# The rotary exchange of even and odd partitions moves from DMA to a VectorE shuffle; gate and bias products are regrouped, and units are placed in other slots

**Profile.** The page is one execution under the profiler, slowest core; times in us unless marked ns, Lnnn a source line. Parts: engine busy times, 40 slices in busy tenths (PEclk is TensorE's granted clock), DMA queues, the critical chain, the costliest instruction groups (busy, mean ns, idle before and its releaser), DMA issues.

```text
span 3837.6 us, 88277 instructions
## 1 busy us (share of the span) xinstructions
PE 3547.3 (92%) x29120; PEld 2973.7 (77%) x29120; DVE 2232.2 (58%) x6569; ACT 2342.5 (61%) x6698; POOL 2126.6 (55%) x1928
## 2 busy tenths in 40 slices
PE   3899999999999999999999999999999999999998
PEld 3777787777787777887777787778777777877786
DVE  4466555565565665555655656556556556566564
ACT  4665666556666665666656666556656566565573
POOL 3555665556655556655556655566555566555661
PEclk9999999999999999999999999999999999999999
DMA  4000010000000000100000000001000000000000
GB/s 137 23 23 28 28 33 26 25 25 28 30 32 25 25 25 28 33 29 23 24 31 28 32 25 25 25 28 33 29 23 24 31 28 32 25 25 25 28 33 6
DMA packets 85758, 113.54 MB, mean 30 GB/s; under 512 B 16192, under 2 KB 49472, under 8 KB 85312
## 3 DMA queue, kind: packets, MB, share of 16 engines
q1 hardware_dynamic: 84608, 107.30, 8.2%
q10 hardware_dynamic: 704, 0.27, 0.0%
HBM read 32.03 MB, written 8.39 MB: 11 GB/s over the span
## 4 chain that ended last, share of the span: by engine, by line
PE 55%; POOL 17%; issue 14%; DVE 9%; ACT 3%; DMA 1%; POOLq 0%; DVEq 0%; ACTq 0%; SPq 0%
PE unit_ps L476 13%; PE unit_ps L486 9%; PE oT_ps L596 8%; POOL probs L1058 7%; PE pT_ps L579 7%; PE score_ps L563 6%; PE wo_ps L620 6%; POOL rope L1070 4%; POOL swap L1066 4%; PE unit_ps L464 4%; DVE neg_max L851 2%; PE unit_ps L495 1%; DVE xn L804 1%; DVE g_exp L837 1%; ACT probs L730 1%
## 5 line engine op out<-in xcount | busy, mean ns | idle before, releaser
L1058 POOL TENSOR_TENSOR probs<-probs,inv_sum 128x512 f32<-128x512 f32 x1024 | 1062.7, 1041 | 1082.5 <-DVE inv_sum L845 1081.2
L719 ACT ACTIVATE pT<-pT_ps 128x512 f32<-128x512 f32 x1024 | 603.0, 592 | 117.3 <-PE pT_ps L579 117.3
L730 ACT ACTIVATE probs<-score_ps,neg_max 128x256 f32<-128x256 f32 x1024 | 475.3, 473 | 309.5 <-DVE neg_max L851 309.5
L730 ACT ACTIVATE probs<-probs,neg_max 128x256 f32<-128x256 f32 x1024 | 509.3, 500 | 224.5 <-DVE probs L862 222.0
L579 PE MATMUL pT_ps<-ident,probs 128*128 128x128 f32 x4096 | 632.8, 281 | 13.4 <-POOL probs L1058 13.3
L579 PEld LDWEIGHTS pT_ps<-ident,probs 128*128 128x128 f32 x4096 | 453.2, 142 | 221.4 <-issue 185.8
L862 DVE TENSOR_SCALAR_CACHE_REDUCE probs<-score_ps,mask_add 128x256 f32<-128x256 f32 x1024 | 448.4, 480 | 249.4 <-PE pT_ps L579 132.4
L596 PE MATMUL oT_ps<-pT,v_sb 128*64 128x256 f32 x4096 | 560.1, 395 | 7.8 <-ACT pT L719 7.8
L476 PE MATMUL unit_ps<-xs_hi,w_lo 128*128 128x256 f32 x1536 | 471.3, 307 | 53.8 <-DVE xs_lo L868 46.9
L851 DVE TENSOR_REDUCE neg_max<-score_ps 128x2 f32<-128x512 f32 x512 | 327.2, 679 | 306.8 <-PE score_ps L563 306.8
L476 PE MATMUL unit_ps<-xs_hi,w_hi 128*128 128x256 f32 x1536 | 438.9, 286 | 0.0
(11 more groups left out here) (115 smaller groups left out, 8568.6 us busy)
## 6 DMA issues: line engine op xcount, KB each, us to landing
swap<-raw SPq DMA_DIRECT2D x512, 128.0 KB, 2.0
x_in<-dram_x SPq DMA_DIRECT2D x32, 256.0 KB, 3.0
xn<-dram_ctx SPq DMA_DIRECT2D x32, 256.0 KB, 2.9
layer_out<-x SPq DMA_DIRECT2D x32, 256.0 KB, 2.2
swap<-dram_bout SPq DMA_DIRECT2D x32, 128.0 KB, 3.1
probs<-dram_ckv SPq DMA_DIRECT2D x6, 256.0 KB, 3.9
probs<-dram_we SPq DMA_DIRECT2D x4, 256.0 KB, 3.8
pT<-dram_we SPq DMA_DIRECT2D x4, 256.0 KB, 3.8
```

What stands on the lines that cost most here:

```text
L719: nc.scalar.activation(flat(pT[:, s % 2, :, :]), pT_ps[s % 2][:], ACT.Copy).then_inc(pT_ready.sem, 1)
L730: last = nc.scalar.activation(dst, src, ACT.Exp, bias=neg_max[:, h % STATS, t:t + 1], scale=1.0 if h < H else -1.0, accum_out=row_sum[:, h ...
L1058: nc.gpsimd.tensor_tensor(weights, weights, inv.unsqueeze(2).to_broadcast([P, NT, T]), ALU.mult).then_inc(probs_ready.sem, 1)
```

**Old kernel.**

| what | value |
|---|---|
| time, median of 3 runs (range) | 3843.31 us (3839.14 to 3844.49) |
| the profiled execution's own time, and its span | 3839.38 us, 3837.6 us |
| TensorE matmuls (PE) | 3547.3 us busy, 92% |
| ScalarE (ACT) | 2342.5 us, 61% |
| VectorE (DVE) | 2232.2 us, 58% |
| GpSimd (POOL) | 2126.6 us, 55% |
| mean granted TensorE clock | 0.992 |
| chain that ended last | PE 55%, POOL 17%, issue 14%, DVE 9%, ACT 3%, DMA 1% |
| the two copies that exchange partitions | 512 DMA issues of 128 KB, 2.0 us to landing |

**Task.**

```python
def _rope(x, cos, sin):
    xe, xo = x[..., 0::2], x[..., 1::2]
    return jnp.stack([xe * cos - xo * sin, xe * sin + xo * cos], axis=-1).reshape(x.shape)
...
h = layernorm(x); q, k, v = split(h @ Wq), split(h @ Wk), split(h @ Wv)
x = x + merge(softmax(_rope(q) @ _rope(k).T / 8) @ v) @ Wo
h = layernorm(x); q, k, v = split(h @ cWq), *split(ctx @ cWkv)
x = x + merge(softmax(q @ k.T / 8 - (1 - mask) * 1e6) @ v) @ Wout + bout
h = layernorm(x); p = softmax(h @ Wg); top2 = normalised two largest of p
x = x + sum over the two experts e of top2[e] * (h @ We[e] + be[e])
```

**Modification.**

`raw`, ScalarE's copy and the swapping DMAs are removed. VectorE, after the cosine product, reads the same PSUM bank again with a shuffle that exchanges neighbouring partitions and writes `swap`; the bank is free after the shuffle. The factor 1/8 of q is folded into the self-attention weights at loading. The gate logits take the high and the low part of Wg side by side: 8 matmuls instead of 12 per element, and two more VectorE instructions add the halves. The bias product contracts over 64 rows, zero beyond 8, instead of 8, and stands ahead of the other work of its slot. Many units stand in other slots or are read LATE instead of NOW.

```diff
 UNITS = {
-    0: [("Q", 2, 0, NOW)],
-    1: [("V", 0, 0, NOW)],
-    2: [("K", 2, 0, LATE)],
-    3: [("V", 1, 0, LATE)],
-    4: [],
-    5: [("Q", 3, 0, LATE)],
-    6: [("V", 2, 0, NOW), ("L3", 0, -1, NOW)],
+    0: [("Q", 2, 0, LATE)],
+    1: [],
+    2: [("V", 0, 0, NOW), ("K", 2, 0, LATE)],
+    3: [],
+    4: [("Q", 3, 0, LATE)],
+    5: [("V", 1, 0, LATE)],
+    6: [("L3", 0, -1, NOW), ("K", 3, 0, LATE)],
     7: [("LG", 0, -1, NOW)],
-    8: [("K", 3, 0, LATE)],
+    8: [("V", 2, 0, NOW)],
     9: [("EX", 0, -1, LATE)],
-    10: [("EX", 1, -1, NOW), ("EX", 2, -1, LATE)],
-    11: [("V", 3, 0, NOW)],
+    10: [("EX", 1, -1, LATE), ("V", 3, 0, LATE)],
+    11: [],
     12: [],
-    13: [("K", 4, 0, NOW), ("GT", 0, -1, NOW)],
-    14: [("EX", 3, -1, LATE)],
-    15: [],
+    13: [("EX", 2, -1, LATE)],
+    14: [("EX", 3, -1, NOW)],
+    15: [("GT", 0, -1, LATE)],
     16: [],
-    17: [("EX", 4, -1, NOW)],
+    17: [("K", 4, 0, NOW), ("EX", 4, -1, LATE)],
     18: [("EX", 5, -1, NOW), ("K", 5, 0, NOW), ("V", 4, 0, LATE), ("EX", 6, -1, LATE), ("L2", 0, 0, LATE)],
     19: [("Q", 4, 0, NOW), ("EX", 7, -1, NOW)],
...
-    28: [("Q", 0, 1, NOW), ("K", 7, 0, LATE)],
-    29: [("V", 6, 0, LATE)],
-    30: [("K", 0, 1, LATE)],
+    28: [("Q", 0, 1, LATE)],
+    29: [("V", 6, 0, NOW)],
+    30: [("K", 7, 0, NOW), ("K", 0, 1, LATE)],
     31: [],
     32: [("Q", 1, 1, LATE)],
-    33: [("V", 7, 0, NOW)],
-    34: [("K", 1, 1, LATE)],
+    33: [],
+    34: [("V", 7, 0, NOW), ("K", 1, 1, LATE)],
     35: [],
 }
...
-    "context": 9,
-    "mask": 8,
+    "context": 10,
+    "mask": 7,
...
-    "projection first": [3, 7, 31],
+    "projection first": [7, 31, 35],
...
-                for i in range(2):
-                    sp.dma_start(swap[i::2], raw[1 - i::2]).then_inc(swapped.sem, 16)
...
-                        last = tile_product(ps[:, t * E:(t + 1) * E], t, wg_hi, wg_lo, 0, E)
+                        c0 = 2 * t * E
+                        for c in range(NC):
+                            tokens = slice(t * P, (t + 1) * P)
+                            nc.tensor.matmul(ps[:, c0:c0 + 2 * E], xf_hi[:, c, tokens], wg_both[:, c, :],
+                                             start=c == 0, stop=c == NC - 1, skip_group_check=True)
+                            last = nc.tensor.matmul(ps[:, c0:c0 + E], xf_lo[:, c, tokens], wg_both[:, c, 0:E],
+                                                    start=False, stop=c == NC - 1, skip_group_check=True)
...
+                    if bias_first(s) and exists(b, UNITS[s][0][2]):
+                        unit(b, s, 0, *UNITS[s][0][:3])
                     if meets_values(s) and s != AT["last values"][0]:
                         values(b, s)
...
-                    nc.scalar.activation(flat(raw[:]), ps, ACT.Copy,
-                                         scale=q_scale(g) if kind == "Q" else 1.0).then_inc(raw_ready.sem, 1)
...
-                dve.wait_ge(raw_ready.sem, raw_ready.at(b, off, n + 1))
+                projected = q_projected if kind == "Q" else k_projected
+                dve.wait_ge(projected.sem, projected.at(b, off, g + 1))
+
+                dve.wait_ge(roped.sem, roped.at(b, off, n))
                 cos = cos_sb[:].unsqueeze(1).to_broadcast([P, NC, T])
...
+                nc.vector.tensor_tensor(rope[:, n % 2, :, :], ps.rearrange("p (c t) -> p c t", c=NC), cos,
+                                        ALU.mult).then_inc(cos_done.sem, 1)
+                nc.vector.stream_shuffle(flat(swap[:]), ps, [i ^ 1 for i in range(32)]).then_inc(swapped.sem, 1)
...
+                    both = ps[:, 0:2 * NT * E].rearrange("p (t n) -> p t n", t=NT)
+                    nc.vector.tensor_copy(g_logit[:], both[:, :, 0:E]).then_inc(logits_read.sem, 1)
+                    dve.wait_ge(logits_read.sem, logits_read.at(b, off, 1))
+                    nc.vector.tensor_tensor(g_logit[:], both[:, :, E:2 * E], g_logit[:],
+                                            ALU.add).then_inc(logits_read.sem, 1)
```

More of the change, by code:

```diff
@@ L114 @@
     22: [],
-    23: [("V", 5, 0, NOW)],
+    23: [("V", 5, 0, LATE)],
     24: [("K", 6, 0, LATE)],
     25: [("Q", 6, 0, NOW)],
-    26: [("Q", 7, 0, NOW)],
+    26: [("Q", 7, 0, LATE)],
     27: [("L1", 0, 1, NOW)],
-    28: [("Q", 0, 1, NOW), ("K", 7, 0, LATE)],
-    29: [("V", 6, 0, LATE)],
-    30: [("K", 0, 1, LATE)],
+    28: [("Q", 0, 1, LATE)],
+    29: [("V", 6, 0, NOW)],
+    30: [("K", 7, 0, NOW), ("K", 0, 1, LATE)],
     31: [],
     32: [("Q", 1, 1, LATE)],
-    33: [("V", 7, 0, NOW)],
-    34: [("K", 1, 1, LATE)],
+    33: [],
+    34: [("V", 7, 0, NOW), ("K", 1, 1, LATE)],
     35: [],
 }
-TURN = 2
-SPLIT = 3
 FLAT = [u for s in range(SLOTS) for u in UNITS[s]]
@@ L147 @@
 AT = {
+    "turn": 2,
+    "split": 3,
     "statistics 3": 4,
@@ L161, with bias_first @@
     "residual 3": 3,
-    "projection first": [3, 7, 31],
+    "projection first": [7, 31, 35],
 }
+def bias_first(s):
+    return s % 2 == 0 and UNITS[s] and UNITS[s][0][0] == "BI"
 def layer(nc, x_d, ctx_d, mask_d, sq_d, sk_d, sv_d, so_d, cq_d, ckv_d, co_d, bout_d, wg_d, we_d,
@@ L190, in layer @@
         wg_f = sb("wg_f", [P, NC, E])
-        wg_hi = sb("wg_hi", [P, NC, E], F32R)
-        wg_lo = sb("wg_lo", [P, NC, E], F32R)
+        wg_both = sb("wg_both", [P, NC, 2 * E], F32R)
         cos_sb = sb("cos_sb", [P, T])
@@ L207, in layer @@
         swap = sb("swap", [P, NC, T])
-        raw = sb("raw", [P, NC, T])
-        be_sb = raw[0:E, 0, 0:D]
-        gatesT, bout_sb = swap[0:E, 0, 0:T], swap[:, 1, 0:D]
+        be_sb = rope[0:HD, 0, 0, 0:D]
+        gatesT, bout_sb = swap[0:HD, 0, 0:T], swap[:, 1, 0:D]
         q_both = sb("q_both", [P, 2, HG, T], F32R)
@@ L241, in layer @@
         g_val = sb("g_val", [P, NT, 2])
-        g_first = g_prob
+        g_first = g_logit = g_prob
         g_second = g_exp
@@ L267, in layer @@
         stored = Signal("stored", 1, 16)
-        swapped = Signal("swapped", 2 * NG, 32)
         be_loaded = Signal("be_loaded", 1, 16)
@@ L293, in layer @@
         v_ready = Signal("v_ready", 2 * NG)
-        raw_ready = Signal("raw_ready", 2 * NG)
         gate_exp = Signal("gate_exp", 1)
@@ L298, in layer @@
         cos_done = Signal("cos_done", 2 * NG)
+        swapped = Signal("swapped", 2 * NG)
         q_ready = Signal("q_ready", 2 * NG)
@@ L310, in layer @@
         gate_max = Signal("gate_max", 1)
+        logits_read = Signal("logits_read", 2)
         gate_step = Signal("gate_step", GATE_STEPS)
@@ L327, in read_signal @@
             if kind in ("Q", "K") and g < NG:
-                return cos_done, order_of(kind, g) + 1
+                return swapped, order_of(kind, g) + 1
             return {"V": (v_ready, g + 1), "Q": (q_ready, g + 1), "K": (k_ready, g + 1),
-                    "L1": (xs_ready, 1), "L2": (xs_ready, 2), "L3": (xf_ready, 1), "LG": (gate_exp, 1),
+                    "L1": (xs_ready, 1), "L2": (xs_ready, 2), "L3": (xf_ready, 1), "LG": (logits_read, 2),
                     "GT": (gatesT_ready, 1), "BI": (bias_added, 1), "EX": (expert_added, 2 * g + 2)}[kind]
@@ L353, in q_scale @@
         def q_scale(g):
-            return SCALE if g < NG else -SCALE
+            return 1.0 if g < NG else -SCALE
         def pieces(hi, lo):
@@ L374, in stage_list @@
                         src = w[c * P:(c + 1) * P, c0 + n * 512:c0 + (n + 1) * 512]
-                    out.append((src, w_hi[:, m, j * 512:(j + 1) * 512], w_lo[:, m, j * 512:(j + 1) * 512]))
+                    out.append((src, w_hi[:, m, j * 512:(j + 1) * 512], w_lo[:, m, j * 512:(j + 1) * 512],
+                                1.0 if m else SCALE))
             for c in range(NC):
@@ L378, in stage_list @@
                     src = we_d[2 * j:2 * j + 2, c * P:(c + 1) * P, :].rearrange("e p n -> p e n")
-                    out.append((src, we_hi[:, c, j * 512:(j + 1) * 512], we_lo[:, c, j * 512:(j + 1) * 512]))
+                    out.append((src, we_hi[:, c, j * 512:(j + 1) * 512], we_lo[:, c, j * 512:(j + 1) * 512], 1.0))
             return out
@@ L396, in _ @@
         def _(sp):
-            for j, (src, _, _) in enumerate(STAGES):
+            for j, (src, _, _, _) in enumerate(STAGES):
                 slot = j % len(stages)
@@ L424, in body @@
                     for kind, g, off, _ in UNITS[s]:
-                        if kind in ("Q", "K") and g < NG and exists(b, off):
-                            swap_halves(b, kind, g, off)
                         if kind == "K" and g == NG and exists(b, 0):
@@ L431, in body @@
                             if exists(b, -1):
+                                sp.wait_ge(q_ready.sem, q_ready.at(b, 0, NG))
                                 sp.dma_start(be_sb, be_d).then_inc(be_loaded.sem, 16)
                         if kind == "K" and g == NG and exists(b, -1) and not exists(b, 0):
+                            sp.wait_ge(q_ready.sem, q_ready.at(b, -1, NG))
                             sp.dma_start(be_sb, be_d).then_inc(be_loaded.sem, 16)
```

(37 more changed lines are left out.)

**Effect.** The edit saved 2.4% of the run time.

The changed kernel takes 3749.11 us (median of 4 runs, 3743.08 to 3755.07), against 3841.22 us before in the same session. The ratio is 0.9757, with a 95% interval of 0.9741 to 0.9774: faster by about 92 us.

What follows compares the result with a forecast made beforehand. The prediction took TensorE to bound the kernel, busy 3547 of 3838 us, so only its work and waits counted. Sum: 3843 - 45 (bank waits) - 14 (gate matmuls) + 5 (new waits) = 3789 us, range 3755 to 3828.

Steps and rivals of the forecast that it cites:

- TensorE's wait at the loop's back edge: Largest TensorE wait, 71.1 us in 29 times, listed under a low part of q: claimed to stay unchanged.
- 45 us for two waits for PSUM banks: TensorE's waits behind Q3's cosine product and at slot 10's second expert: 45 of 69.5 us counted as gained.
- TensorE's wait for the bank of Q3: Transposition behind Q3's cosine product waits 34.7 us; Q3 comes one slot earlier, so this was counted among the gains.
- The wait for the experts' bank: Second expert of slot 10 waits 34.8 us behind K3's product; K3 moves and the copy disappears, counted among the gains.
- The gate products save 14 us: TensorE's gate logits: four matmuls fewer per batch at 0.11 us each, 0.44 x 32 = 14 us less work.
- The shuffle costs 0.69 us and gives back 5 us: VectorE: 256 added shuffles at 0.69 us, 177 us in all, of which 5 us return as new TensorE waits.
- The strongest way to the other side: Shuffle takes some 1.4 us, delays row maxima and bank releases; about 3865 us; chance of slower by over 0.2%: 0.12.
- The bias products keep their number: TensorE's bias products: their number was claimed unchanged, with no term for them in the sum.

**Why the prediction was wrong in its size.**

The main cause of the gain: the shuffle takes a copy out of ScalarE's line, and only this makes the new slots pay. ScalarE works in order. On the old path it had to wait for a rotated product and copy it (0.6 us) before the softmax exponentials that stood behind. With the new slots alone the kernel took 3878 us, slower than before by 0.84%; with the shuffle and the new products in the old slots 3842 us, no change (ratio 0.9991, 0.9976 to 1.0005); with all of it 3749 us. Putting back nothing but ScalarE's wait and a copy that nobody reads brought the changed kernel from 3749 to 3869 us. In that run exponentials whose row maxima were ready at 1949.6 us, and for which ScalarE was free at 1950.52, began at 1951.90, behind the copy. The Trainium skill states the order ("PSUM — Partial Sum Buffer", the section on engine and sequencer instructions): "ScalarE/VectorE/GpSimdE queues are strict FIFO". This trace agrees, with these times.

The step that failed is a term of the sum put at zero. The prediction let TensorE's wait at the loop's back edge, the jump from the end of the loop's body to its start, stay at 71.1 us; it fell by 18.7 us. A second term was too large: 45 us for two waits for PSUM banks, of which 31.6 came. Point by point, in the profiled executions, whose span fell by 84.5 us:

- **TensorE's wait for the bank of Q3 (the fourth rotated q product) would go.** It did: 34.7 us before, none after. Moving Q3 alone one slot earlier in the old kernel also removes it, but then the scores wait 37.5 us longer for ScalarE, whose copy for Q3 stands ahead of exponentials; with a shorter wait for the experts' bank that kernel took about 28 us less. The prediction did not see that the old path had this price, and so took the gain for the slots' own.
- **The wait for the experts' bank would mostly go.** It did not: 34.8 us became 37.9. The prediction put it on the cosine product of K3 (the fourth rotated k product) and its wait for the copy. K3 did move, but the value projection that took the second place in slot 10 needs the same bank, behind the same expert additions; in the element looked at these stand behind the gate table and two row maxima on VectorE. So of the 45 us counted for both waits, 31.6 came.
- **The gate products save 14 us.** Right: 0.89 us instead of 1.34 per element, 14.4 us.
- **The wait at the loop's back edge would stay.** That it is the edge and not a low part of q was right: with the new slots alone the same wait carries the name "issue", 30 times. But it fell from 71.1 to 52.4 us, 18.7 us. The cause is one value projection, V7, moved between the last values and the last projection of the loop's body. With V7 alone moved back, the edge returned to its old length, and the whole rose by 51 us to 3800 us. The profiled executions differ by 47 us: 18 us of waits and 29 us of busy time, since the clock then fell to 1.2 GHz at each of the edges looked at.
- **The shuffle costs 0.69 us and gives back 5 us.** It takes 0.739 us. In the new slots it returns little: TensorE's wait for softmax weights grew by 6.8 us and the one for pT, their transposed form, fell by 5.7. In the old slots the wait for Q3's bank grew by 20 us. The strongest way to the other side, a shuffle of 1.4 us, did not come about.
- **The bias products keep their number, and so their cost.** They kept the number, but with the scores ahead of them they took 0.21 us less in one element, about 7 us over 32.

The sum is then 31.6 + 18.7 + 14.4 = 64.7 us, less about 1 us of small waits, and with the bias products about 71. Some 14 us of the 84.5 were not traced to a cause; nearly 12 of them are TensorE's busy time, and the granted clock does not explain them, since both kernels spend 65 us at the lower level. The too large term for the banks hid part of what was left out: without it the forecast would have been further off.

Of the 92 us of median time, then, taking the copy out is what turns the new slots from a loss into a gain, and V7's place is worth up to half. A row of the kernel before could have told the first: ScalarE stood idle for 79.0 us until products were there for its copies, with exponentials behind them.

How the edge works, as far as the traces show it: a 16 KB packet of instructions is fetched at each edge, and it starts a median of 2.88 us before the first scores in the kernel before, 2.82 us in the changed one and 2.89 us with V7 back. What differs is how much of this is covered by matmuls still running: 0.52, 1.13 and 0.52 us. With V7 in its new place the last projection's operand is ready 1.43 us early instead of just in time. Our reading, which fits these numbers and was not tested beyond moving V7, is that TensorE's instruction stream then runs further ahead of its matmuls and meets the branch sooner. The Trainium skill ("Runtime: NRT & Kernel Launch", section on instruction fetch) says that a taken branch to a page outside the window forces a DMA fetch before execution goes on. The traces agree in that a fetch precedes the first scores at each edge, by the 2.8 to 2.9 us above; the window itself does not show in them.

What stays open: why the clock falls at nearly every edge with V7 back, and only at some in the kernel before, whose edges are as long (mean 2.45 us); so how much of the 29 us belongs to V7's place in general is not settled. It is open too whether ScalarE's wait or the 0.6 us of copying costs more.

**What to carry to other kernels.**

Before moving work between slots, look at each in-order engine for instructions that wait for a late producer with ready work behind them: the price is not only the instruction's own time but also the engine's idle time before it, and what it costs shows in other engines' waits. Test parts of a change both alone and together: here neither the slots nor the shuffle gained anything by itself, although one unit of the slots, moved alone, gained 28 us. At a loop's back edge, make the operands of the last work early, so that the instruction stream can reach the branch while work is still running; here moving V7 took 0.6 us off each edge.

**What was not expected of the hardware.**

- A back edge of the loop leaves TensorE idle for 1.5 to 2.8 us. It is not GpSimd's write that it waits for, though the profile names it at some edges: with V7 back that write ended at 1914.47, 1.1 us before the scores began, and the wait stands under "issue", no other engine shown. A lower clock can follow it: with V7 back, in the 10 us from the edge on, the granted clock was 0.83 of full speed, and 67 us more at the lower level went with 29 us more busy time.
- Some small VectorE instructions are stretched when GpSimd works. In the gate table of the changed kernel the same operation on 128x8 elements took 1.40 us and then 0.28; the first ended together with GpSimd's instruction, which ran from 1923.94 to 1925.21 us. Not all are: a search for the eight largest beside another GpSimd instruction took 0.17 us.

```profile
1923.84 1.40 DVE L835 TENSOR_SCALAR g_prob<-iota_sb,g_idf,g_val 128x8 f32<-128x8 f32 x1
...
1925.35 0.28 DVE L835 TENSOR_SCALAR g_prob<-iota_sb,g_idf,g_val 128x8 f32<-128x8 f32 x1
```

This chain stands ahead of the expert additions for which TensorE still waits 37.9 us; whether it sets that wait was not tried.
